# Which half tiles a stage leaves gathered, where the state-space weights are centred, and where the last image's tokens wait

**Trace summary.** How to read it: one execution, slowest core, us unless ns; L and a number is a source line. 1 busy time by engine, 2 the same in 40 slices (tenths; PEclk the granted TensorE clock), 3 DMA queues, 4 the chain that set the end, 5 groups by cost and what they waited for, 6 DMA issues and landing times. The chain is left out here.

```text
span 9281.0 us, 92405 instructions
## 1 busy us (share of the span) xinstructions
PE 7287.0 (79%) x25600; PEld 3843.7 (41%) x25600; DVE 5642.1 (61%) x10172; ACT 3124.2 (34%) x9060; POOL 5026.7 (54%) x5182
## 2 busy tenths in 40 slices
PE   8182838358797798788968978799689798989966
PEld 3031313123564443345644433466444345654433
DVE  3366656656798855668987556699865214552053
ACT  3121212111354343215533431255244204544431
POOL 0577777767686576667856767678567201210000
PEclk9596868669798899888989989799799898989977
DMA  0536353544222233432223344322233400000026
GB/s 22 147 105 180 103 171 113 163 124 141 87 80 75 82 111 118 140 117 88 80 70 96 111 124 144 107 77 81 77 96 111 84 33 14 1 3 1 1 55 210
DMA packets 568759, 867.97 MB, mean 94 GB/s; under 512 B 231360, under 2 KB 392232, under 8 KB 564656
## 3 DMA queue, kind: packets, MB, share of 16 engines
q0 software_dynamic: 223776, 611.36, 22.1%
q1 hardware_dynamic: 344464, 250.60, 9.3%
HBM read 775.68 MB, written 85.93 MB: 93 GB/s over the span
## 5 line engine op out<-in xcount | busy, mean ns | idle before, releaser
L641 POOL DMA_INDIRECT att_got<-table,att_rec x4644 | 4491.4, 967 | 2199.2 <-issue 1291.1
L691 DVE TENSOR_TENSOR att_prod<-att_got,att_ps 128x2304 f32<-128x2304 f32 x256 | 653.5, 2553 | 953.5 <-DMA att_got<-table,att_rec 940.7
L718 DVE TENSOR_REDUCE att_raw<-att_prod 128x64 f32<-128x2304 f32 x256 | 1051.7, 4108 | 26.9
L1009 PE MATMUL l_ring<-l_img,l_taps 128*128 128x512 f32 (+2 forms) x2160 | 809.1, 611 | 107.4 <-DMA l_taps<-in_l_phase_taps_dram 103.1
L2078 PE MATMUL l3a_ps_s<-l3a_xT 128*128 128x512 f32 x1536 | 788.3, 596 | 27.0 <-PEq L2077 27.0
L2091 PE MATMUL l3a_ps_o<-l3a_E,l3a_xn 128*128 128x512 f32 x1536 | 787.2, 595 | 8.4 <-PEq L2090 8.1
L2126 ACT ACTIVATE l3a_E<-l3a_ps_s,l3a_shift 128x512 f32<-128x512 f32 x768 | 526.9, 686 | 568.1 <-ACTq L2125 567.7
L712 DVE TENSOR_TENSOR att_prod<-att_got,att_ps 128x2304 f32<-128x2304 f32 x256 | 653.8, 2554 | 25.3 <-DVE att_ps L707 3.3
L694 DVE TENSOR_REDUCE att_dots<-att_prod 128x72 f32<-128x2304 f32 x256 | 653.0, 2551 | 6.8
L738 ACT ACTIVATE att_prob<-att_logit,att_top 128x9 f32<-128x9 f32 x512 | 149.8, 294 | 1374.9 <-ACTq L735 1374.2
L1009 PEld LDWEIGHTS l_ring<-l_img,l_taps 128*128 128x128 f32 (+2 forms) x2160 | 337.7, 191 | 579.0 <-issue 445.8
(11 more groups left out here) (785 smaller groups left out, 13284.6 us busy)
## 6 DMA issues: line engine op xcount, KB each, us to landing
att_got<-table,att_rec POOLq DMA_INDIRECT x4662
l3m_w<-in_l3f_weight_dram SPq DMA_DIRECT2D x32, 1024.0 KB, 7.8
table<-l0b_xt SPq DMA_DIRECT2D x96, 256.0 KB, 5.3
att_rec<-records SPq DMA_DIRECT2D x129, 154.0 KB, 2.4
l_taps<-in_l_phase_taps_dram SPq DMA_DIRECT2D x12, 1344.0 KB, 6.4
records<-l0b_rec SPq DMA_DIRECT2D x12, 1232.0 KB, 13.5
l_taps<-in_l_phase_taps_dram SPq DMA_DIRECT2D x12, 960.0 KB, 5.3
table<-l0a_xt SPq DMA_DIRECT2D x32, 256.0 KB, 3.9
```

What stands on the lines that cost most here:

```text
L641: pool.indirect_dma_start(self.got[half][:, at, :], None, self.table, bass.IndirectOffsetOnAxis(ap=self.rec[k][:, row:row + 1].bitcast(U32 ...
L691: nc.vector.tensor_tensor(by_group, keys, q.unsqueeze(2).to_broadcast([P, 2, 4 * K2, HC]), ALU.mult).then_inc(self.scored, 1)
L718: nc.vector.tensor_reduce(raw, by_group.rearrange("p g n f -> p g f n"), AX.X, ALU.add).then_inc(self.weighted, 1)
L1009: return nc.tensor.matmul(banks[half][:], taps[m % 2][part, block_row * k + i, :], img[level % 2][part, g, y:y + HALF, xx:xx + W], start=s ...
```

**Starting point.**

| | us |
|---|---|
| time, median of 3 runs (lowest, highest) | 9256.03 (9255.35, 9257.07) |
| the profiled execution's own time | 9282.75 |
| its span | 9281.0 |
| PE busy | 7287.0 (79%), granted clock 0.868 |
| DVE busy | 5642.1 (61%) |
| ACT busy | 3124.2 (34%) |
| POOL busy | 5026.7 (54%) |
| L641, the gathers on POOL, x4644 | 4491.4, 967 ns each |
| idle of DVE before L691, on the gathers' DMAs | 940.7 |

**Reference program.**

```python
# layer 0: deformable attention, 4 groups x 9 taps, bilinear: 4 cells per tap
x = x + _L0_conv_ref(_gn(x), ...)
...
# layer 2: two state-space passes over the tokens (forward, backward), then 8 experts
t = t + _L2_attn_ref(_ln_t(t), ...)
t = t + _L2_ffn_ref(_ln_t(t), ...)
# layer 3: token attention, then a gated mixture (64 experts, 8 tokens each)
t = t + _L3_attn_ref(_ln_t(t))
t = t + _L3_ffn_ref(_ln_t(t), ...)

def _mamba3(x, in_proj, conv_w, conv_b, ...):
    zxbcdt = x @ in_proj
    z, xbc, dt = jnp.split(zxbcdt, ...)
    xp = jnp.pad(xbc, ((0, 0), (K - 1, 0), (0, 0)))
    conv = sum((xp[:, i:i + l, :] * conv_w[:, i] for i in range(K))) + conv_b
...
```

**Modification.** Three things. (1) The state-space and token-attention stages gathered both halves of the next stage's first tile, the second half after all their other work; now they gather only the first half, and layer 1 and the experts gather the second half of their first tile themselves. Layer 1 and the experts still leave nothing gathered. The block ahead of the loop over images gathers one half instead of two. (2) The eleven centred weight matrices of the state-space stage are made once, in the block beside which the first two tiles are attended, and stored to DRAM; each image loads them from there. (3) The last image's tokens are not stored; the gating stage takes them as its first image from the buffer that they are in, and loads the other three.

```diff
-    def tiles(self, tile, count, fresh=False, first="half"):
+    def tiles(self, tile, count, fresh=False, first="half", last="half"):
...
-        if self.first != "half" and j == 0 and place < 4:
+        if self.first == "own" and j == 0 and place < 4:
             return
-        if self.first == "full" and j == self.count - 1 and place >= 4:
+        if self.last == "none" and j == self.count - 1 and place >= 4:
             return
...
     def pool_first(self, pool):
-        if self.count and self.first == "empty":
+        if self.count and self.first == "own":
             for half in range(2):
                 self.gather(pool, 0, half, 0, self.UNIT)
-
-    def pool_ahead(self, pool):
-        if self.count and self.first == "empty":
-            self.gather(pool, self.count, 1, 0, self.UNIT)
...
-def attend_start(nc, attend, count):
+def attend_start(nc, attend, count, w, centered):
...
         @block.sync
         def _(sp):
+            for dst, name in loads:
+                sp.dma_start(dst[:], w[name]).then_inc(S["consts"], 16)
+            sp.dma_start(ones[:], w["ones"][0:1, :]).then_inc(S["consts"], 16)
...
             attend.load(sp, 0)
+            sp.wait_ge(S["centered"], len(to_center))
+            for src, name in ((w_conv, "conv"), (w_z, "z"), (w_dt, "dt")):
+                sp.dma_start(centered[name], src[:]).then_inc(S["kept"], 16)
             for place in places:
                 attend.sync(sp, *place)
+            sp.wait_ge(S["kept"], 48)
+
+        @block.tensor
+        def _(pe):
...
+            for k, (weights, bias) in enumerate(to_center):
...
+                ins = nc.tensor.matmul(dst, center[:], weights, start=True, stop=bias is False)
...
         @block.vector
         def _(dve):
+            dve.wait_ge(S["consts"], NC)
+            for d in range(2):
+                for i in range(KC):
+                    nc.vector.tensor_tensor(w_conv[:, d, i, :], w_conv[:, d, i, :], w_xbc[:, d, :], ALU.mult)
+            nc.vector.tensor_scalar(b_conv[:], b_conv[:], 1.0 / P, None, ALU.mult).then_inc(S["weights_ready"], 1)
             for place in places:
                 attend.vector(dve, *place)
...
@@ attend_finish
-            attend.gather(pool, 0, 1, 0, attend.UNIT)
...
@@ layer1_phases, layer2_mamba, layer2_experts, layer3_attention
-            more.pool_ahead(pool)
...
@@ layer2_mamba
-            pe.wait_ge(S["weights_ready"], 1)
-            spare = [ps_y, ps_s, ps_bc, ps_t]
-            for k, (weights, bias) in enumerate(to_center):
-                after("centered", k - 3)
-                dst = spare[k % 4][:, 0:weights.shape[-1]]
-                ins = nc.tensor.matmul(dst, center[:], weights, start=True, stop=bias is False)
-                if bias is not False:
-                    ins = nc.tensor.matmul(dst, ones[0:1, :], bias, start=False, stop=True)
-                ins.then_inc(S["to_center"], 1)
-            pe.wait_ge(S["centered"], len(to_center))
...
@@ layer3_attention
-            store_tokens(sp, out, xt, b, stored_later or S["stored"])
-            if not stored_later:
-                sp.wait_ge(S["stored"], 16 * LOADS)
+            if stored_later:
+                store_tokens(sp, out, xt, b, stored_later)
...
-def layer3_experts(nc, x, out, chosen, w):
+def layer3_experts(nc, x, last, out, chosen, w):
...
+    IMAGES = (B - 1, *range(B - 1))
-        xt = [so.sb(f"xt{b}", [P, T, C]) for b in range(B)]
+        xt = [last] + [so.sb(f"xt{b}", [P, T, C]) for b in range(1, B)]
...
-                for b in range(B):
-                    load_tokens(sp, xt[b], x, b, loaded[b])
+                for b in range(1, B):
+                    load_tokens(sp, xt[b], x, IMAGES[b], loaded[b])
...
-                places = (attend.tiles((b + 1) * T + sum(BESIDE[:n]), BESIDE[n], fresh=(n == 0), first=("full", "empty")[n % 2])
-                          for n in range(4))
+                places = (attend.tiles((b + 1) * T + sum(BESIDE[:n]), BESIDE[n], fresh=(n == 0),
+                                       first=("half", "own")[n % 2], last=("none", "half")[n % 2]) for n in range(4))
```

More of the change, by code:

```diff
@@ L585, in __init__ @@
         self.tile, self.count, self.fresh = 0, 0, False
-        self.again, self.first = 0, "half"
-    def tiles(self, tile, count, fresh=False, first="half"):
-        self.tile, self.count, self.fresh, self.first = tile, count, fresh, first
+        self.again, self.first, self.last = 0, "half", "half"
+    def tiles(self, tile, count, fresh=False, first="half", last="half"):
+        self.tile, self.count, self.fresh, self.first, self.last = tile, count, fresh, first, last
         return self
@@ L739, in scalar @@
                                           accum_out=self.total[:, at:at + 1]).then_inc(self.prob_ready, 1)
-def attend_start(nc, attend, count):
+def attend_start(nc, attend, count, w, centered):
     attend.tiles(0, count, fresh=True)
     [places] = attend.share(1)
-    with nc.Block() as block:
+    with ExitStack() as stack:
+        s = Scope(nc, "cw", stack)
+        center, ones = s.sb("center", [P, P]), s.sb("ones", [1, P])
+        w_conv, w_xbc, b_conv = s.sb("w_conv", [P, 2, KC, CONV]), s.sb("w_xbc", [P, 2, CONV]), s.sb("b_conv", [1, 2, CONV])
+        w_z, w_dt = s.sb("w_z", [P, 2, DI]), s.sb("w_dt", [P, 2 * NH])
+        spare = [s.ps(f"spare{n}") for n in range(4)]
+        S = {n: s.sem(n) for n in "consts weights_ready to_center centered kept".split()}
+        loads = [(w_conv, "conv_w"), (w_xbc, "w_xbc"), (b_conv, "conv_b"), (center, "center"), (w_z, "w_z"), (w_dt, "w_dt")]
+        NC = 16 * (len(loads) + 1)
+        to_center = [(w_conv[:, d, i, :], i == KC - 1 and b_conv[:, d, :]) for d in range(2) for i in range(KC)]
+        to_center += [(w_z[:, d, :], False) for d in range(2)] + [(w_dt[:], False)]
+        block = s.block()
         @block.sync
         def _(sp):
+            for dst, name in loads:
+                sp.dma_start(dst[:], w[name]).then_inc(S["consts"], 16)
+            sp.dma_start(ones[:], w["ones"][0:1, :]).then_inc(S["consts"], 16)
             for k in range(2):
@@ L753, in _ @@
             attend.load(sp, 0)
+            sp.wait_ge(S["centered"], len(to_center))
+            for src, name in ((w_conv, "conv"), (w_z, "z"), (w_dt, "dt")):
+                sp.dma_start(centered[name], src[:]).then_inc(S["kept"], 16)
             for place in places:
                 attend.sync(sp, *place)
+            sp.wait_ge(S["kept"], 48)
+        @block.tensor
+        def _(pe):
+            pe.wait_ge(S["consts"], NC)
+            pe.wait_ge(S["weights_ready"], 1)
+            for k, (weights, bias) in enumerate(to_center):
+                if k >= 4:
+                    pe.wait_ge(S["centered"], k - 3)
+                dst = spare[k % 4][:, 0:weights.shape[-1]]
+                ins = nc.tensor.matmul(dst, center[:], weights, start=True, stop=bias is False)
+                if bias is not False:
+                    ins = nc.tensor.matmul(dst, ones[:], bias, start=False, stop=True)
+                ins.then_inc(S["to_center"], 1)
         @block.gpsimd
@@ L772, in _ @@
         def _(act):
+            for k, (weights, _) in enumerate(to_center):
+                act.wait_ge(S["to_center"], k + 1)
+                nc.scalar.copy(weights, spare[k % 4][:, 0:weights.shape[-1]]).then_inc(S["centered"], 1)
             for place in places:
@@ L808, in _ @@
         def _(pool):
-            for half in range(2):
-                pool.wait_ge(attend.gathered[half], 16 * attend.UNIT * (B * T + 2 - half))
+            pool.wait_ge(attend.gathered[0], 16 * attend.UNIT * (B * T + 2))
 def layer0_inputs(i):
@@ L1311, with layer2_mamba @@
 KC = 4
-def layer2_mamba(nc, xt, w, mark, more):
+def layer2_mamba(nc, xt, w, centered, mark, more):
     with ExitStack() as stack:
         s = Scope(nc, "l2a" + mark, stack)
-        ident, ones, center = s.sb("ident", [P, P]), s.sb("ones", [P, P]), s.sb("center", [P, P])
+        ident, ones = s.sb("ident", [P, P]), s.sb("ones", [P, P])
         upto, behind = s.sb("upto", [P, 2, P]), s.sb("behind", [P, 2, P])
@@ L1324, in layer2_mamba @@
         w_conv = s.sb("w_conv", [P, 2, KC, CONV])
-        w_xbc, w_z, w_dt = s.sb("w_xbc", [P, 2, CONV]), s.sb("w_z", [P, 2, DI]), s.sb("w_dt", [P, 2 * NH])
-        b_conv, b_dt = s.sb("b_conv", [1, 2, CONV]), s.sb("b_dt", [P, 2 * NH])
+        w_z, w_dt, b_dt = s.sb("w_z", [P, 2, DI]), s.sb("w_dt", [P, 2 * NH]), s.sb("b_dt", [P, 2 * NH])
         a_log, d_half = s.sb("a_log", [P, 2 * NH]), s.sb("d_half", [P, 2 * NH])
@@ L1344, in layer2_mamba @@
         ps_o = ps_t[:, DI:DI + C]
-        names = ("ident_here consts weights_ready to_center centered mv_ready var_ready std_ready normed x_turned x_copied dt_ready "
+        names = ("ident_here consts mv_ready var_ready std_ready normed x_turned x_copied dt_ready "
                  "dt_chain dt_made abs_ready soft_ready dA_ready log_ready cum_ready decay_ready tables_ready "
```

(40 more changed lines are left out.)

**After the run.** Run time went down by 1.3%.

| | before | after |
|---|---|---|
| time, median of 4 runs each on one chip (lowest, highest), us | 9255.69 (9253.91, 9257.07) | 9145.45 (9135.83, 9151.95) |
| ratio, 95% interval | | 0.987 (0.9858 to 0.9882) |
| the profiled execution's own time, us | 9282.75 | 9145.07 |
| its span, us | 9281.0 | 9143.3 |
| granted clock | 0.868 | 0.873 |

The medians lie 110 us apart, the two profiles 138: the profiled execution of the kernel before was 27 us above its median, the one of after on it.

What follows compares the result with a forecast made beforehand. The prediction took the kernel, where the change acts, as bound by handovers between stages. Handovers 50, block ahead of the loop 22, centring 30, gating 17, less 8 added, made 111: 9256 becomes about 9145 us, range 9105 to 9190.

Steps and rivals of the forecast that it cites:

- the outstanding DMAs: Ends of state-space and attention: POOL's last gather lies 9.7 and 13.9 us ahead; its DMAs seem to hold the block.
- The ends of the state-space stages: Handover from state space to the next stage: about 7.5 us less for each of three images without late gathers.
- The ends of attention: Handover after attention: about 9 us less for each of three images, as a store and the loop's turn stay.
- The block ahead of the loop: Block before the loop over images: loses its 18 gathers outright, 22 us.
- The half tile moved into layer 1 and the experts: Layer 1 and experts: the moved gathers fall where POOL waited for its buffer, and should cost little.
- The strongest rival: Layer 1 and experts, three images: moved half tile costs its full 22.5 us, 135 us; time near 9280; slower 0.02.
- The weights centred once: State-space starts: 12 us of centring goes; gain 6 us for each of three images, 12 for the last, 30 us.
- The gating stage: Gating: DVE's wait of 19.52 us for a store and a load falls to 2 to 3, gaining 17 us.
- What was added: Kernel start: the weights load ahead of the first record and delay the first gather, costing 8 us.

**Why the prediction of 9145 us came out, and which of its reasons did not.**

**The main cause.** The change made the kernel 110 us faster, 9255.69 to 9145.45 us. Alone, in the kernel before, its part on the gathers gave 69 us, the weights centred once 26 and the last image's tokens kept on the chip 18. The 69 us come from GpSimd, which no longer works at the ends of stages. An end of a stage waits for a DRAIN of GpSimd, an instruction that every engine has at a block's end, ahead of the meeting. Before, it finished 8.9 us after GpSimd's last instruction at the ends of the state-space stages and 7.5 to 22.6 us after it at those of attention. That instruction was the last of 18 gathers issued behind everything else, and the DRAIN outlasted VectorE. The rows of the state-space stage's end of image 2, before (duration in ns, lowest, median and highest, then first and last start in us; a q marks the engine's sequencer):

```profile
L1318 POOLq DRAIN  x1: 26724/26724/26724, 6530.5 to 6530.5; - x1
...
L1318 DVEq DRAIN  x1: 2210/2210/2210, 6547.6 to 6547.6; - x1
...
L1318 DVEq EVENT_SEMAPHORE  x1: 21/21/21, 6557.4 to 6557.4; - x1
```

VectorE has drained at 6549.8; GpSimd, whose last gather ended at 6548.35, at 6557.2, 8.9 us later; at 6557.4 VectorE is let through. After:

```profile
L1353 POOLq DRAIN  x1: 9181/9181/9181, 6450.2 to 6450.2; - x1
...
L1353 DVEq DRAIN  x1: 2212/2212/2212, 6476.5 to 6476.5; - x1
...
L1353 DVEq EVENT_SEMAPHORE  x1: 21/21/21, 6478.9 to 6478.9; - x1
```

GpSimd's DRAIN still ends 7.4 us after its last instruction, a product (6452.01 to 6459.4), but 19 us before VectorE is done, so it costs nothing. (The ratio of this part alone was 0.9924, interval 0.9908 to 0.9941. 22 of its 69 us are the block ahead of the loop, where the gathers themselves and not the DRAIN lay bare.)

**The step that failed: the outstanding DMAs "seem to hold the block open".** The prediction took the 9.7 us between the last gather and the experts' start for DMAs still under way. At the ends of the state-space stages none were. Of image 2's last gather, which ended at 6548.35, the last packet had been moved by 6550. This is all that the gathers' queue moved from 6549 to 6557, and from 6550 on the trace has no packet:

```profile
q0 software_dynamic: 48, 0.13, 5.9%
```

The DRAIN ended at 6557.2 all the same. With the 18 late gathers gone and two small products, which start no DMA, put at the end of GpSimd's work instead, the next stage still began 8.2 us after the second product. Two late gathers in that place held it for 8.4 us after their end as well; moved 4.3 us earlier, they held it 4.3 us less. It is GpSimd's DRAIN after its last instruction, product or gather, in a stage in which GpSimd gathers; at the end of the last image's state-space stage, without gathers, the DRAIN ended within 0.1 us of the last product, and why is open. The Trainium skill, page "Perfetto Trace Analysis", section "DMA Instruction — SWDGE (GPSIMD)", says that the profile's end of such a DMA is when GpSimd has written the last descriptor, not when the data has moved. The trace agrees: packets of the last gather moved until about 1.4 us after its end. By that alone the DMAs could have been the hold; the packets' end at 6549.8 and the run with products decide against them here. At the third end of attention DMAs were outstanding, as shown below. Where the reason was wrong it did no harm to the sum, since either way the hold vanishes with the late gathers. It would have misled a change that put something else there, say replaced the gathers' tail by a computation.

**The ends of the state-space stages: 7.5 us each expected, 7.4 us found.** VectorE's idle went from 8.29 to 0.85 us, and with this part alone the stages became 7.1 to 7.4 us shorter.

**The ends of attention: 9 us each expected, 7.6, 7.0 and 22.0 us found.** Two were over-sized, because the store of the tokens and the turn of the loop leave 11.11 us between VectorE's work on either side, not 9.9. The third was missed by 13 us. It had been read from image 1, and image 2's end was another. SyncE's first load of the next stage came at 7289.44, and before it, in the kernel before:

```profile
7260.37 23.73 SPq L1776 DMA_DIRECT2D tokens_out<-tokens  x4
...
7262.44 0.95 POOL L641 DMA_INDIRECT att_got<-table,att_rec  x1 [0.30 <-issue]
```

```profile
L2031 POOLq DRAIN  x1: 37581/37581/37581, 7248.4 to 7248.4; - x1
```

GpSimd's DRAIN ended 22.6 us after its last gather (7263.4 to 7286.0), where image 1's ended 7.5 us after. Here DMAs really were outstanding. The gathers' queue, from 7230 to 7264 and in the same stretch of image 1, 5430 to 5464 (packets, MB, share of 16 DMA engines):

```profile
q0 software_dynamic: 959, 2.62, 83.8%
```

```profile
q0 software_dynamic: 1320, 3.58, 34.4%
```

That is 475 ns of an engine for each packet against 142. The queue fell behind, moved 501 more packets, those of about ten gathers, after 7264, and ended at 7282.7, 19.3 us after the last gather; the DRAIN ended 3.3 us later. Behind image 1 the queue's last packet ended 4.2 us after the last gather, at 5478.0, and the DRAIN 3.4 us later. The kernel's code says what is special here: the tile behind image 2's last belongs to no image. Its record is filled with zeros, so all 36 gathers of the two halves read with index zero, and the packets became slow at about 7220, where these 36 begin. That one index for all of them makes a packet slow was not tested alone. The store's four issues on SyncE also stretched over 23.73 us, beside this backlog. After the change the second half of that tile is gathered by nobody, and its 18 gathers are gone altogether; the first half still is, and GpSimd's DRAIN ends 11.7 us after it, at 7171.4, but 6 us before VectorE is done. SyncE's store and first load of the next stage, after:

```profile
7177.63 3.22 SPq L1788 DMA_DIRECT2D tokens_out<-tokens  x4
...
7186.22 0.37 SPq L940 DMA_DIRECT2D l1z_ident<-in_c_ident_dram  x1
```

The stage took 521.7, 521.2 and 521.7 us in the three profiles that have the late gathers, and 501.0 and 499.7 in those without. So the 13 us more belong to this place and go with the gathers; the prediction had no term for it. The three ends gave 37 us in place of 27.

**The block ahead of the loop: 22 us expected, 21.5 and 23.7 found.** Its 18 gathers lay bare behind all other work, and with them went 18 x 1.25 = 22.5 us.

**The half tile moved into layer 1 and the experts: "little", and it is.** The strongest rival gave it 22.5 us in each of six stages, 135 us in all. Layer 1 of the three images changed by -0.2, -0.1 and -3.1 us, the experts by -0.3, -0.2 and -2.7. With the gathers' part alone layer 1 showed +2.6, +7.9 and -3.3, in a stage that ranges from 481 to 495 us over all profiles; a cost of a few us a stage could hide in that, 22.5 could not. GpSimd has the room: it was busy 55% of the span, and VectorE's total wait for gathers went down, from 941 to 911 us.

**The weights centred once: 6 us for each of three images expected, 5.5 to 6.4 found where the gathers' part is in too, 5.3 to 9.1 where it isn't; 12 for the last image expected, 14 to 18 found.** From a stage's first load to its first projection the time of image 2 went from 54.6 to 48.2 us, though the steps' matmuls came 12.8 us sooner. What stands between is the half tile that VectorE attends first:

```profile
5942.47 2.55 DVE L708 TENSOR_TENSOR att_prod<-att_got,att_ps 128x2304 f32<-128x2304 f32 x1
5945.17 4.00 DVE L714 TENSOR_REDUCE att_raw<-att_prod 128x64 f32<-128x2304 f32 x1
5949.31 0.49 DVE L1677 TENSOR_TENSOR l2a_dt<-l2a_ps_seg,l2a_b_dt 128x128 f32<-128x128 f32 x2
```

The matmuls are done at 5945.26, and L1677, which takes them, comes at 5949.31, right behind L714. In the last image nothing is attended, the steps' matmuls come 14 us sooner, and the gain is nearly whole: 13.5 us at the first projection, where VectorE's scaling of the weights (4.3 us) also was ahead of TensorE, a step of the old chain that the prediction left out. Of the other 3.5 us of the 17.0 in that pair of profiles, 2.6 are the first eight projections at another clock. TensorE's row before, and after:

```profile
7748.19 5.49 PE L1415 MATMUL l2az_ps_x<-l2az_w_conv,l2az_xT 128*128 128x384 f32 x8 [1.76 <-DVE l2az_decay L1687]
```

```profile
7631.34 2.85 PE L1436 MATMUL l2az_ps_x<-l2az_w_conv,l2az_xT 128*128 128x384 f32 x8 [1.76 <-DVE l2az_decay L1699]
```

The granted clock of those stretches was 0.50, the lower level of 1.2 GHz, before and 1.00, 2.4 GHz, after. It isn't a gift of the change: the same eight matmuls of a kernel with only the gathers' part changed took 2.85 us, with only the centring's 4.65. The centring's part alone gave 26 us in all (ratio 0.9973, interval 0.9961 to 0.9984).

**The gating stage: 17 us expected, 18 found** (with this part alone, 9246.1 us, ratio 0.9982, interval 0.9972 to 0.9992). VectorE's wait of 19.52 us for a store and a load became 0.99.

**What was added: 8 us expected, 5.7 found.** The first gather came at 303.66 us in place of 298.45, held by the loads of the weights, and the block grew by 5.7.

**The sum.** 111 us were expected and 110 measured, but that closeness is partly luck: attention gave 10 us more than its term by the way image 2 ended, which the prediction did not know of, the last image's centring 2 to 6 more, the start cost 2 less. The stages' gains, read from the two profiles, add up to about 128 us, 18 more than the medians give, in a pair of which the profile before lay 27 us above its median. The three parts measured alone, 69 + 26 + 18 = 113, are the better account. Which stages hold the excess was not settled; layer 1 of one image alone varies by up to 10 us from profile to profile.

**What to carry to other kernels.**

Where stages are blocks with a meeting of all engines at their end, find which engine's last instruction the meeting waits for, by the DRAIN rows of the block's end. In the state-space stage here, in which GpSimd also gathers, a product or a gather within about 8 us of the end, however small, extended the stage, so such a tail belongs into the next stage or before the others' last work. Where GpSimd gathers nothing, read the DRAIN first: at the last image it cost 0.1 us. A busy share says nothing on this; GpSimd was the least loaded engine but one and cost 37 us after attention. Read every instance of a handover and not one: three that looked alike gave 7.6, 7.0 and 22.0 us. And look at what a loop gathers ahead in its last turn: here it was a tile of no image, and the dearest of all.

**What the runs showed of the hardware.**

- The time from GpSimd's last instruction to the end of its DRAIN differs from place to place, and at attention's ends also from image to image. Before: 8.9 us after the last gather at all nine ends of layer 1, the state-space stage and the experts, 8.3, 7.5 and 22.6 us after attention. After: 7.4 us at the three state-space ends (a product last), 4.5, 4.5 and 11.7 us after attention, 2.5 to 2.6 us at the six ends of layer 1 and the experts. 0.07 us at the last image's layer 1 and state-space ends, which have no gathers. What sets it is open.
- A DRAIN's row can begin before its engine's last work and then contains it: GpSimd's at the state-space end before begins at 6530.5, with some fifteen gathers still to come, and is 26724 ns long, of which 8.9 us lie behind the last gather. VectorE's and ScalarE's rows there are 2210 and 1219 ns long, and 10 and 8 ns at attention's end.
- In the kernel before, one gather of each state-space start took about five times as long, while VectorE did eight products of the weights (L1648, 3.8 us): in image 2

```profile
5995.85 5.20 POOL L641 DMA_INDIRECT att_got<-table,att_rec  x1 [0.30 <-issue]
6001.35 0.95 POOL L641 DMA_INDIRECT att_got<-table,att_rec  x1 [0.30 <-issue]
```

  and 4.83 and 4.89 us in the others; with the products gone, no gather there does. But in the block where the kernel after makes the same eight products, the gather beside them was hardly touched:

```profile
302.33 3.85 DVE L801 TENSOR_TENSOR cw_w_conv<-cw_w_conv,cw_w_xbc 128x384 f32<-128x384 f32 x8 [75.14 <-DMA cw_ones<-in_c_ones_dram]
```

```profile
303.66 1.16 POOL L641 DMA_INDIRECT att_got<-table,att_rec  x1 [303.20 <-POOLq L638]
```

  So the coincidence isn't a rule yet; it wasn't tested by itself. The Trainium skill, page "SBUF — State Buffer", section "SBUF: two separate sides", tells that VectorE and GpSimd share a pair of ports which one instruction holds for its whole length, against a VectorE operation with two inputs there only if GpSimd reads. A gather of 5.20 us would fit a lock, one of 1.16 us under the same operation fits the exception.
- GpSimd's first instruction under VectorE's long sum took 2.12 us (a gather) and 2.49 us (a product of 128x256), the one behind it 1.10 and 0.65 us.
